# Head pairs stacked on the partitions of the mixed values, and norm variances by pairs of chunks

**Profile.** How to read it: one execution, slowest core, us unless ns; L and a number is a source line. 1 busy time by engine, 2 the same in 40 slices (tenths; PEclk the granted TensorE clock), 3 DMA queues, 4 the chain that set the end, 5 groups by cost and what they waited for, 6 DMA issues and landing times.

```text
span 321.1 us, 12135 instructions
## 1 busy us (share of the span) xinstructions
PE 278.8 (87%) x5288; PEld 205.2 (64%) x5288; DVE 212.1 (66%) x496; ACT 224.9 (70%) x428; POOL 70.6 (22%) x131
## 2 busy tenths in 40 slices
PE   3999999999958998888988888889888896987894
PEld 3999988899846765555655556556555564765452
DVE  3656896677766674766747747567476656766585
ACT  1536879998936568676595676756867769776785
POOL 5010000000011332333314333234233233222000
PEclk9999999999996899999999999999999999999999
DMA  7999999882000000000000000000000000000002
GB/s 291 431 429 432 420 434 403 326 294 119 2 0 4 2 4 0 6 2 2 3 4 2 2 2 2 2 5 2 3 2 4 2 2 2 4 3 2 2 0 70
DMA packets 3651, 29.89 MB, mean 93 GB/s; under 512 B 400, under 2 KB 912, under 8 KB 1424
## 3 DMA queue, kind: packets, MB, share of 16 engines
q1 hardware_dynamic: 3600, 29.12, 22.3%
HBM read 28.57 MB, written 0.56 MB: 91 GB/s over the span
## 4 chain that ended last, share of the span: by engine, by line
PE 32%; ACT 28%; DVE 26%; POOL 7%; issue 4%; DMA 2%; SPq 0%; POOLq 0%; ACTq 0%
PE ps L639 6%; ACT sqp L334 6%; DVE pt L1323 4%; ACT arena L438 3%; POOL pn L1572 3%; ACT L470 3%; DVE hp L1306 3%; PE ps L776 3%; DVE arena L1343 2%; PE ps L866 2%; ACT arena L433 2%; DVE sm L1316 2%; DVE mx L1341 2%; DMA arena<-in_x 2%; PE ps L793 2%
## 5 line engine op out<-in xcount | busy, mean ns | idle before, releaser
L334 ACT ACTIVATE sqp<-arena 128x3072 f32<-128x3072 f32 x16 | 44.1, 2759 | 14.4 <-DMA arena<-in_x 14.3
L639 PE MATMUL ps<-arena,wp 128*64 128x128 f32 x768 | 48.2, 284 | 1.1 <-DMA arena<-in_x 1.1
L639 PEld LDWEIGHTS ps<-arena,wp 128*64 128x64 f32 x768 | 44.0, 143 | 2.5 <-DVE wp L1199 1.2
L808 PE MATMUL ps<-arena,vo_all 128*128 128x136 f32 x256 | 38.5, 294 | 4.0 <-ACT arena L427 3.8
L808 PEld LDWEIGHTS ps<-arena,vo_all 128*128 128x128 f32 x256 | 32.7, 194 | 10.9 <-ACT arena L427 10.8
L1208 DVE TENSOR_TENSOR sqp<-sqp 128x1536 f32<-128x1536 f32 x16 | 28.1, 1756 | 15.4 <-ACT sqp L334 15.3
L433 ACT ACTIVATE arena<-arena 128x272 f32<-128x272 f32 x32 | 13.7, 429 | 31.4 <-DVE arena L1343 31.4
L1572 POOL TENSOR_TENSOR pn<-arena,ri 128x272 f32<-128x272 f32 x32 | 21.3, 664 | 46.9 <-DVE ri L1318 46.9
L1323 DVE STREAM_TRANSPOSE pt<-pn 128x512 f32<-128x512 f32 x32 | 22.6, 707 | 13.5 <-POOL pn L1572 13.5
L776 PE MATMUL ps<-hp,mu_all 64*64 64x136 f32 x256 | 27.6, 302 | 2.7 <-POOL hs L1550 2.7
L779 PE MATMUL ps<-hs,mu_all 64*64 64x136 f32 x256 | 27.6, 303 | 0.0
(11 more groups left out here) (191 smaller groups left out, 598.9 us busy)
## 6 DMA issues: line engine op xcount, KB each, us to landing
arena<-in_x SPq DMA_DIRECT2D x16, 1536.0 KB, 11.0
pt<-in_pk SPq DMA_DIRECT2D x1, 1280.0 KB, 15.2
pk<-in_pk SPq DMA_DIRECT2D x1, 642.0 KB, 9.7
pk<-in_pk SPq DMA_DIRECT2D x1, 606.0 KB, 7.6
out<-arena SPq DMA_DIRECT2D x4, 136.0 KB, 1.8
hp<-in_pk SPq DMA_DIRECT2D x1, 408.0 KB, 3.2
hp<-in_pk SPq DMA_DIRECT2D x1, 384.0 KB, 8.2
```

The costliest lines, as they stand in the source:

```text
L334: act.activation(sqp[:, q % 2, :], xin[:, q % RING, :, :].rearrange("p k n -> p (k n)"), ACT.Square).then_inc(s["squares"], 1)
L639: mm = pe.matmul(ps_patch(c)[64 * f:64 * f + 64, :], wp[:, HALF * h2 + j, :], xin[:, q % RING, j, f * PC:(f + 1) * PC], start=(h2 == 0 and ...
L808: mm = pe.matmul(ps_o, vo_all[:, l, hd * 128:hd * 128 + 128], G[:, c, :, :, :].rearrange("p (i h) a t -> p i h (a t)", h=HEADS)[:, :, hd, ...
```

**Timings so far.**

| what | value |
|---|---|
| time, median of 2 runs | 325.2 us (324.23 to 326.18) |
| profiled execution: time, span | 322.8 us, 321.1 us |
| TensorE matmuls, busy | 278.8 us (87%), 5288 records |
| TensorE weight loads, busy | 205.2 us (64%) |
| VectorE, ScalarE, GpSimd, busy | 212.1, 224.9, 70.6 us |
| chain that ended last | PE 32%, ACT 28%, DVE 26%, POOL 7% |
| granted TensorE clock, mean | 0.989 |

**Task.**

```python
for i in range(DEPTH):                       # 4 layers, 4 heads of 64
    h = _ln(x, attn_ln_g[i], attn_ln_b[i])
    q, k, v = split(h @ Wqkv[i])             # per head
    a = softmax(q k^T * scale)
    o = a v
    x = x + o @ Wo[i] + bo[i]
    h = _ln(x, ff_ln_g[i], ff_ln_b[i])
    x = x + gelu(h @ W1[i] + b1[i]) @ W2[i] + b2[i]
```

**Patch.**

`mixed` makes two products where it made one, each over two of the four heads: heads 0 and 1 go to partitions 0 to 63 of `G` and heads 2 and 3 to 64 to 127, for one half of the images after the other. So 16 products of 68 columns become 32 of 34. `vo_all` holds the matrices of two heads one below the other, without zeros, and `attention_out` makes four products of 128x64 in place of four of 128x128: two halves of the images, which fill the two halves of the output's partitions, times two steps that add up. The zeroing of `vo_all` goes, and half of the small products that make it. `mlp_variance` makes one product of 272 columns for every second chunk in place of one of 136 for each.

```diff
-        vo_all = sb("vo_all", 128, DEPTH, HEADS * 128)
+        vo_all = sb("vo_all", 128, DEPTH, 2, 64)
...
-                for f in range(2):
-                    r = slice(64 * f, 64 * f + 64)
-                    act.activation(vo_all[r, l, :].rearrange("p (a b c) -> p b a c", b=2, c=128)[:, :, :, r],
-                                   ps[r, 6:8, 0:128].rearrange("p b (a c) -> p b a c", a=2), ACT.Copy).then_inc(s["mu_sb"], 1)
+                for e in range(2):
+                    r = slice(64 * e, 64 * e + 64)
+                    act.activation(vo_all[r, l, :, :], ps[r, 6:8, r], ACT.Copy).then_inc(s["mu_sb"], 1)
...
             def mlp_variance(k):
                 p, second = divmod(k, 2)
+                if not second:
+                    return
                 pe.wait_ge(s["fsq"], k + 1)
...
-                if p and not second:
+                if p:
                     pe.wait_ge(s["fln"], p)
-                pe.matmul(ps_fvar(p)[:, second * CC:(second + 1) * CC], ones_bd, chunk(sq, k % NCH), start=True, stop=True).then_inc(s["fvar"], 1)
+                pe.matmul(ps_fvar(p), ones_bd, wide(sq, p % NW), start=True, stop=True).then_inc(s["fvar"], 2)
...
-                for hd in range(HEADS):
-                    mm = pe.matmul(ps_o, vo_all[:, l, hd * 128:hd * 128 + 128],
-                                   G[:, c, :, :, :].rearrange("p (i h) a t -> p i h (a t)", h=HEADS)[:, :, hd, :],
-                                   start=(hd == 0), stop=(hd == HEADS - 1))
+                g = G[:, c, :, :, :].rearrange("p (i f j) a t -> p i f j (a t)", i=2, f=2)
+                for j in range(2):
+                    for f in range(2):
+                        mm = pe.matmul(ps_o[64 * f:64 * f + 64, :], vo_all[:, l, j, :], g[:, :, f, j, :], start=(j == 0), stop=(j == 1))
                 mm.then_inc(s["ops"], 1)
...
                 for i in range(2):
-                    for a4 in range(4):
-                        for f in range(2):
-                            r = slice(32 * a4, 32 * a4 + 32)
-                            mm = pe.matmul(ps_g[64 * f:64 * f + 64, a4, i * HEADS * TOK:(i + 1) * HEADS * TOK],
-                                           htok[r, 2 * c + i, 64 * f:64 * f + 64], p[r, f, i, :, 0:TOK], start=True, stop=True)
+                    for f in range(2):
+                        for a4 in range(4):
+                            for e in range(2):
+                                r = slice(32 * a4, 32 * a4 + 32)
+                                g = slice((2 * i + f) * 2 * TOK, (2 * i + f + 1) * 2 * TOK)
+                                mm = pe.matmul(ps_g[64 * e:64 * e + 64, a4, g], htok[r, 2 * c + i, 64 * f:64 * f + 64],
+                                               p[r, f, i, 2 * e:2 * e + 2, 0:TOK], start=True, stop=True)
```

More of the change, by code:

```diff
@@ L342, in fused_weights @@
                     return
-                if k == DEPTH:
-                    act.wait_ge(s["w_zero"], 1)
-                for f in range(2):
-                    r = slice(64 * f, 64 * f + 64)
-                    act.activation(vo_all[r, l, :].rearrange("p (a b c) -> p b a c", b=2, c=128)[:, :, :, r],
-                                   ps[r, 6:8, 0:128].rearrange("p b (a c) -> p b a c", a=2), ACT.Copy).then_inc(s["mu_sb"], 1)
+                for e in range(2):
+                    r = slice(64 * e, 64 * e + 64)
+                    act.activation(vo_all[r, l, :, :], ps[r, 6:8, r], ACT.Copy).then_inc(s["mu_sb"], 1)
             def embed_out(c):
@@ L717, in fuse @@
                     right = wT[r, l, hd // 2, :] if k < DEPTH else wo[r, 2 * l + hd // 2, :]
-                    for f in range(2):
+                    for f in range(2) if k < DEPTH else (hd // 2,):
                         mm = pe.matmul(ps[64 * f:64 * f + 64, 6 + hd % 2, hd // 2 * 64:hd // 2 * 64 + 64], wT[r, l, g + hd // 2, :], right,
@@ L1264, in scaled_w1 @@
             def scaled_w1():
-                dve.wait_ge(s["w_zero"], 2)
+                dve.wait_ge(s["w_zero"], 1)
                 for f in range(2):
@@ L1539, in _ @@
         def _(pool):
-            for zero in (vo_all[:, :, :], w1s[:, :, :, :]):
-                pool.memset(zero, 0.0).then_inc(s["w_zero"], 1)
+            pool.memset(w1s[:, :, :, :], 0.0).then_inc(s["w_zero"], 1)
             pool.memset(pn[:, :, TOK:32], 0.0).then_inc(s["pads"], 1)
```

**After the run.** The edit cost 2.2% of the run time.

| | before | changed |
|---|---|---|
| median, us (range) | 325.4 (323.0 to 329.7, 10 runs) | 341.0 (330.2 to 350.1, 11 runs) |
| ratio of the undisturbed runs | 1 | 1.0219, 95% interval 1.0127 to 1.0312 |
| granted clock, mean of an execution, median of 13 executions (run beside the experiments) and of 12 | 0.989 | 0.941 |

The ratio leaves out executions much longer than the kernel's fastest, and these are most of the changed kernel's (it rests on two, 330.2 and 333.9 us); so there are two numbers to explain, 2.2% (7 us) and the 15.6 us between the medians. The profiled execution of the changed kernel took 341.6 us.

A forecast was written before the change was run, and what follows sets the result against it. The prediction took a ring of waits through all engines, about 20.9 us per four chunks, as the bound. About 0.3 us more per round, 2.5 us over eight, less 2 us from off-chain TensorE work, gave 326 us, range 317 to 331.

The forecast's parts named there:

- the sum of a round: Per four chunks: 0.3 + 0.3 us for two mixings, 0.15 for the wider variance, less 0.43: about 0.3 us more.
- one ring of waits: In the layers, a chain of waits through all engines, repeating every four chunks in about 20.9 us, without the output product.
- work taken off TensorE beside that ring: Output product 0.6 us shorter in each of 32 chunks, 19 us of work off the chain; 2 us counted as gained.
- The mixing on the ring: 64 records of half the columns instead of 32: about 0.3 us more per mixing, two mixings per round on the chain.
- The output product: Eight records of attention's output product: 1.19 us falls to 0.6 us per chunk, off the chain.
- The variances: Per round, the second variance becomes 272 wide, 0.15 us more; the first, ahead of the MLP product, goes, 0.43 us less.
- The strongest way to slower: All 32 mixings delay their chunks by 0.34 us, nothing comes back: 336 us; chance of over 2% slower 0.09.

**Why the prediction was wrong.**

The forecast was 326 us, within 2%; measured were 341.0 us at the median, from 330.2 to 350.1 us, and 2.2% more than before in the two quickest executions. The main cause is the mixing, the products that apply the probabilities to the tokens: cutting each of them in two halved the columns but not the time of a record. With that cut alone the kernel before went from 323.6 to 333.1 us (ratio 1.030). With the old mixing put back into the changed kernel (which then pairs the heads wrongly, with the same work in all other places) the median was 327.9 us against 323.6 us, and the four quickest executions were even with the kernel before (ratio 0.998).

The step that failed is the last one, from the sum of a round to the time. The forecast added up one ring of waits that closes once in a round of four chunks, at the full clock, and counted work taken off TensorE beside that ring as 2 us gained. It put waits for TensorE's instructions and falls of its clock at nothing, without a reason; these put the time outside the range, and the work taken off lowered the clock. Term by term:

- **The mixing on the ring: right in kind, too small.** The forecast said that the pace is the issue of records, not columns, and that two mixings of a round are on the chain, 0.3 us each. A mixing went from 0.49 to 0.86 us, and the round by 0.72 us with this alone, where 0.6 was forecast. The Trainium skill, page "TensorEngine Tiling (Array Packing)", section Instruction Overhead, advises not to take a tiling factor from a dimension that is already small; the trace agrees, since 32 such records of 17 columns took 0.45 us and 32 of 68 columns 0.49 us in the kernel before.
- **The output product: the price was right, the gain was not.** 0.6 us was forecast, 0.68 us measured, and 2 us counted as gained over the whole. Made wide again in the changed kernel (1.19 us) it left the rounds at 21.39 us: nothing gained. Only with the old mixing is it worth 0.16 us a round.
- **The variances: the gain on the ring was taken for the gain of the round.** The forecast took 0.15 us more for the wider variance and 0.43 us less for the one that goes, 0.28 us net, off each round. Alone in the kernel before, the new variances gave 0.05 us (20.87 to 20.82), because another path of nearly the same length then sets the end; with the cut mixing they gave 0.20 us (21.59 with it alone, 21.39 with the variances too and a wide output product).
- **So the sum per round was 0.3 us and should have been 0.52 us**, 4.2 us over eight rounds, 329.6 us, inside the range of 317 to 331 us.
- **Not in the sum, first: waits for TensorE's instructions.** The changed kernel spends about 260 instructions a chunk, 128 of them in 0.86 us of mixing, so ends of 256-instruction blocks fall into mixing after mixing, and six waits in the layers took 0.7 to 1.0 us each. With 128 more instructions ahead of the layers these waits left their places, and two (0.5 and 1.0 us) came up further on; a second profile of the unaltered kernel had them at the same instructions. The Trainium skill, page "Runtime: NRT & Kernel Launch", section Instruction fetch mechanics, says that blocks of 256 instructions are fetched while the one before runs and that crossing a boundary is mostly hidden; the block size agrees, but waits of up to 1.01 us were not hidden here.
- **Not in the sum, second: the clock.** In both profiles of the changed kernel TensorE's clock fell from 2.4 to 1.2 GHz at the end of that row of waits (for 10.2 and 13.7 us), and the rounds with these falls took 25.25 and 25.70 us in place of 21.39. Over its 12 executions the time goes with the granted clock: 330.2 us at 0.983, 341.0 us at 0.924, 350.1 us at 0.891. A straight line through the 12 gives 332 us at 0.989, the clock of the kernel before; by that I estimate that of the 15.6 us between the medians about 6.5 come at an equal clock and about 9 go with the clock.

What brings the clock down is shown in part. The medians of the granted clock are 0.989 before, 0.986 with the cut mixing alone, 0.986 with the new variances alone, 0.982 with all but the short output product, 0.959 with all but the cut mixing, and 0.941 with everything. So falls come with the shorter output product. The waits may add to them: the longest falls inside the layers of the changed kernel (10.2 and 13.7 us) stand at the end of the row of waits. No run shows that by itself, and with the cut mixing alone there were shorter waits of the kind (0.2 to 0.6 us) and no fall behind them. The forecast booked 19 us of TensorE's work, saved off the chain, as a small gain. With the wide product put back the median clock rose from 0.941 to 0.982 and the median time was 337.0 us; but at clocks of 0.98 and more that variant took 333.0 to 337.8 us, no less than the changed kernel at 0.979 and 0.983 (333.9 and 330.2 us). So the saved work cost clock, and bought no time on the ring.

The strongest way to slower that the forecast named was that every mixing delays its chunk by 0.34 us, 336 us in the end. It came near the measured time by luck: two of four mixings count, and the rest is instruction supply and clock. How much of the part that goes with the clock is due to the waits stays open.

**What to carry to other kernels.**

Before a small product is cut finer, count its instructions: where a record of a quarter of the columns already takes the same time, twice the records take nearly twice the time (0.49 to 0.86 us here). Work taken off beside the chain that ends last need not give anything, and on TensorE it can cost: here the granted clock fell with it. So look at the granted clock of every run, not at the busy time. When a step on the ring is shortened, look for the path next to it: here it seems to have been only 0.05 us away in a round of 20.87.

**What the hardware showed unexpectedly.**

TensorE's instructions came in blocks of 256 here (50 packets of 16 KB for 12865 instructions), and dense stretches of small records outran them: waits of 0.2 to 1.0 us inside or just behind a mixing, ending at the same instructions in both profiles of the changed kernel, 2.2 to 2.7 us after the packet had begun. Giving TensorE a longer product between them (1.19 us instead of 0.68) removed three of the six. Before the fall at 179 us TensorE had been busy 0.86 of 2.00 us (176 to 178 us); at half clock it was busy 3.37 and then 4.00 of 4.00 us before the clock rose again.
